# A recurrent scan: expert layer in half-precision parts, blocks of 8 steps, and VectorE's work in a step in another order

## The chip, the cores and the metric

The kernel runs on one core of one Trainium2 chip. The metric is the device time of one execution in microseconds (us); three runs of the kernel before gave 5060.59, 5070.73 and 5075.04, median 5070.73.

## The reference, cut to what matters

Four layers follow each other, each adding to `x` (8 x 256 x 512). The change touches one place: the scan in which layer 1 and the recurrent half of layer 2 run together.

```
# layer 1, recurrent half: a gated cell over 256 steps, state h of 8 x 512
gh = h @ W_hh + b_hh            # gi, the input half, was computed before the scan
r, z = sigmoid(i_r + h_r), sigmoid(i_z + h_z)
n = tanh(i_n + r * h_n)
h = (1 - z) * n + z * h
# layer 1, expert half, on every h: base product plus the adapter of the best of 8 experts
x = x + h @ W_base.T + b_base + 2 * (onehot(argmax(h @ router_W.T)) * (h @ A)) @ Bw
# layer 2, recurrent half: per step t four evaluations (Runge-Kutta) of
dq = q - q**3/3 - p + x[:, t] + tanh(q) @ coupling.T + bias
dp = 0.08 * (q + 0.7 - 0.8 * p)
q, p = clip(q_next), clip(p_next)
```

## The kernel before, in words

All work of the scan is written out step by step for every engine in the function `scan`; each engine has its own queue, in the order in which the code emits it, and engines wait for each other on semaphores. The gates (the cell of layer 1) run `LEAD` steps ahead of the oscillator (layer 2), because the oscillator needs `x` after layer 1's experts. So there are three stretches: `LEAD` steps of gates alone, then steps with both, and at the end `LEAD` steps of the oscillator alone. The expert half is done for blocks of `TL` steps; the work of a block is spread over the offsets `i` of the following steps.

A matrix product with a recurrent state is done in half precision in parts: the state as a high part (`hx`, `kx`), a scaled high part and a low part (`hl`, `kl`), the weights as `whi` and `wlo` (`chi` and `clo` for the oscillator). `products_low` (line 631) uses the low weights and the high part, `products_high` (line 634) the high weights and both other parts. The gates have three groups, reset, update and candidate (`R_`, `Z_`, `N_`). TensorE emits, per step, four evaluations of the oscillator with pieces of the gates' products between them and the expert work last:

```
evaluate(t,0)
gate_low(s,R_,0,4); gate_low(s,N_,0,2)
evaluate(t,1)
gate_low(s,N_,2,4); gate_high(s,R_,0,4); gate_high(s,N_,0,1)
evaluate(t,2)
gate_high(s,N_,1,4); gate_low(s,Z_,0,4)
evaluate(t,3)
gate_high(s,Z_,0,4); experts(s)
```

An evaluation is a ring. ScalarE takes the tanh of the state twice, as high part (line 723) and in single precision (724), scales the high part (726) and squares the state (728). TensorE does the low products; VectorE forms the low part (`low_part`, line 852); TensorE does the high products; VectorE computes the cubic term (`cubic`, 855) and the rest (`total`, through the helper `stt` at line 763) into PSUM and sums everything (`end`, 863). After the fourth evaluation it limits the state (867) before anything else goes on.

VectorE's pieces for the gates stand between these: `pre` and `arg` prepare a sigmoid's argument, `hid_n`, `reset` and `cand` the candidate, `diff`, `upd`, `state_half` (802) and `state_full` (806) the new state, `low` (770) its low part. GpSimd computes the drive of the next step (`drive`, lines 745 and 747), `E0` (752), and copies the state out (756).

The experts, in single precision: `experts` of TensorE does the router and adapter product at offsets 0 and 1 (663), 16 base products at offsets 2 to 9 (669), a transpose at 4 (672), and the adapters' second product at 10 and 11 (676). VectorE picks the expert at offsets 2 and 3 (812 to 821) and adds the result and the bias into `XT` at offset 12 (826). GpSimd's first `drive` of a block waits for that. SyncE loads two weights of the next stage after the last gate step.

Of the kernel before, what the change touches and what calls it, by code (L numbers as in the profile page):

```python
# [573 lines left out]
LEAD, TL = 29, 16  # L574

def scan(nc, K, XT, GRZ, HQ, wm, whi, wlo, chi, clo, bhn, cond_d, bias_d, wb_d, bb_d, ar_d, bw_d, wup, wdn, wup_d, wdn_d, s_pw):

    with ExitStack() as c:
# [49 lines left out]
        def _(e):  # L628
# [3 lines left out]
            def products_high(P,hi,x,m0,j):  # L632
                for kc in range(KC):
                    i=T.matmul(P[:,:,j*NB:(j+1)*NB],hi[:,kc,(m0+j)*128:(m0+j+1)*128],x[:,kc,:,:],start=False,stop=kc==KC-1,skip_group_check=True)  # L634
                return i
# [1058 lines left out]
```

## Time and profile before

| | us |
|---|---|
| median of three runs (lowest, highest) | 5070.73 (5060.59, 5075.04) |
| profiled execution, time | 5060.11 |
| profiled execution, span of the trace | 5058.5 |
| TensorE busy, share of the span | 4811.2, 95% |
| VectorE busy | 2748.1, 54% |
| ScalarE busy | 1687.5, 33% |
| GpSimd busy | 357.5, 7% |

The profile shows one execution. Busy time is the time in which an engine executes an instruction; TensorE's matmuls overlap, so a busy TensorE is not one at its peak. The share of busy time is an average over stages with different limits, and the scan is one of them. PE is TensorE, DVE VectorE, ACT ScalarE, POOL GpSimd. L723 is line 723 of the kernel.

### The profile page before, as it was taken

The page shows a single profiled execution, that of the slowest core. Times are in us where ns is not written, and L with a number is a line of the kernel's source. Part 1 is how long each engine was busy: PE and PEld are TensorE (multiplying, and loading weights), DVE is VectorE, ACT ScalarE, POOL GpSimd, SP SyncE. Part 2 cuts the span into 40 slices and gives each one's busy share as a digit, 9 for nine tenths or more (in the row PEclk, how much of TensorE's full clock was granted, in tenths as well). Part 3 has the DMA queues.
Part 4 walks back from the last instruction along what each step waited for, and adds up shares of the span by engine and source line. Part 5 has one row for each costly group of instructions (what it writes and reads, how often), then busy time and mean ns, then how long its engine had stood idle before and what let it go on. Part 6 is the DMA issues. An engine that isn't in the chain of part 4 may idle for free. (4 is left out here: it accounts for less than half of the span.)

```text
span 5058.5 us, 197415 instructions
## 1 busy us (share of the span) xinstructions
PE 4811.2 (95%) x83680; PEld 3821.2 (76%) x83680; DVE 2748.1 (54%) x15134; ACT 1687.5 (33%) x7030; POOL 357.5 (7%) x1123
## 2 busy tenths in 40 slices
PE   8999989699999999999998699999999999999999
PEld 3335654699999999999997588789999999444444
DVE  3110020488888888888888726575553342344421
ACT  1101111245555555555554322233322221233320
POOL 1100010011111111111111100000000000000000
PEclk7999989555555555555555599999989999899999
DMA  3202330000000000000001000023320000100000
GB/s 106 106 10 111 150 124 8 16 4 5 5 5 5 5 5 5 5 5 5 5 5 53 13 9 2 33 71 94 92 77 3 3 3 2 47 8 8 10 7 33
DMA packets 52292, 159.62 MB, mean 32 GB/s; under 512 B 13873, under 2 KB 14001, under 8 KB 46272
## 3 DMA queue, kind: packets, MB, share of 16 engines
q1 hardware_dynamic: 45408, 130.70, 7.7%
q8 instruction: 651, 10.67, 0.9%
q0 software_dynamic: 3712, 12.29, 0.7%
q10 hardware_dynamic: 2304, 4.20, 0.2%
q14 instruction: 217, 1.78, 0.1%
HBM read 129.63 MB, written 17.17 MB: 29 GB/s over the span
## 5 line engine op out<-in xcount | busy, mean ns | idle before, releaser
L631 PE MATMUL k_ps<-k_hx,k_wlo 128*128 128x8 f16 x16384 | 604.9, 169 | 95.5 <-ACT k_hx L723 95.0
L631 PEld LDWEIGHTS k_ps<-k_hx,k_wlo 128*128 128x128 f16 x16384 | 545.7, 105 | 135.2 <-ACT k_hx L723 111.0
L634 PE MATMUL k_ps<-k_hl,k_whi 128*128 128x16 f16 x16384 | 590.0, 174 | 2.9 <-issue 0.4
L634 PEld LDWEIGHTS k_ps<-k_hl,k_whi 128*128 128x128 f16 x16384 | 519.4, 104 | 7.4 <-issue 1.8
L631 PE MATMUL g_ps<-g_hx,g_wlo 128*128 128x8 f16 x12288 | 434.2, 168 | 47.1 <-DVE g_hx L802 41.9
L634 PE MATMUL g_ps<-g_hl,g_whi 128*128 128x16 f16 x12288 | 436.9, 174 | 4.2 <-issue 4.1
L631 PEld LDWEIGHTS g_ps<-g_hx,g_wlo 128*128 128x128 f16 x12288 | 384.9, 104 | 59.0 <-DVE g_hx L802 52.3
L634 PEld LDWEIGHTS g_ps<-g_hl,g_whi 128*128 128x128 f16 x12288 | 385.1, 104 | 4.4 <-issue 4.4
L723 ACT ACTIVATE k_hx<-k_q 128x32 f16<-128x32 f32 x768 | 176.1, 229 | 567.1 <-DVE k_q L863 564.1
L1475 DVE TENSOR_REDUCE t_NM<-t_ps 128x1 f32<-128x512 f32 x256 | 165.0, 686 | 218.3 <-PE t_ps L1341 218.3
L863 DVE TENSOR_REDUCE k_q<-k_ps 128x32 f32<-128x96 f32 x768 | 196.8, 256 | 147.6 <-PE k_ps L634 122.0
L1246 DVE TENSOR_TENSOR HQ<-p_ior,p_pm 128x2048 f32<-128x2048 f32 x61 | 139.4, 2290 | 217.0 <-PE p_sim L1065 217.0
L490 DVE TENSOR_TENSOR m_hT<-GRZ,m_ps 128x256 f32<-128x256 f32 (+1 forms) x72 | 36.6, 508 | 383.5 <-ACT GRZ L453 377.4
L1075 PE MATMUL p_dn<-wm,GRZ 128*128 128x128 f32 x2048 | 241.4, 280 | 2.0 <-ACT wm L1133 2.0
L1075 PEld LDWEIGHTS p_dn<-wm,GRZ 128*128 128x128 f32 x2048 | 235.3, 195 | 3.4 <-ACT wm L1133 2.2
L1075 PE MATMUL p_pq<-r_mem,GRZ 128*128 128x128 f32 x2048 | 236.3, 276 | 0.0
L726 ACT ACTIVATE k_hl<-k_hx 128x32 f16<-128x32 f16 x1024 | 235.1, 230 | 0.0
L1075 PEld LDWEIGHTS p_pq<-r_mem,GRZ 128*128 128x128 f32 x2048 | 230.9, 192 | 1.1
L1006 PE MATMUL p_up<-HQ,GRZ 128*128 128x256 f32 x1024 | 225.2, 382 | 1.8 <-PEq L22 1.8
L1006 PEld LDWEIGHTS p_up<-HQ,GRZ 128*128 128x128 f32 x1024 | 196.5, 192 | 29.1 <-issue 1.9
L728 ACT ACTIVATE k_sq<-k_q 128x32 f32<-128x32 f32 x1024 | 218.1, 213 | 0.0
L852 DVE CUSTOM_DVE_ANT_0 k_hl<-k_T,k_hx 128x32 f16<-128x32 f32 x1024 | 191.1, 187 | 7.9 <-ACT k_T L724 0.2
(340 smaller groups left out, 8994.4 us busy)
## 6 DMA issues: line engine op xcount, KB each, us to landing
GRZ<-expert_places SPq DMA_DIRECT2D x64, 512.0 KB, 4.9
wm<-in_w_dram SPq DMA_DIRECT2D x4, 2816.0 KB, 10.2
GRZ<-in_w_dram SPq DMA_DIRECT2D x4, 2816.0 KB, 9.8
m_w<-in_w2a_dram SPq DMA_DIRECT2D x8, 1280.0 KB, 12.6
GRZ<-in_ue_dram SPq DMA_DIRECT2D x8, 1024.0 KB, 7.9
GRZ<-in_x_nat_dram SPq DMA_DIRECT2D x4, 1024.0 KB, 10.3
XT<-in_xT_dram SPq DMA_DIRECT2D x1, 4096.0 KB, 26.9
expert_rows<-wm SPq DMA_DIRECT2D x1, 4096.0 KB, 17.3
```

The source lines that it names most:

```text
L490: V.tensor_tensor(hT[0:M,m,0:n],sA[0:M,st,0:n],ps[st*2+1][0:M,0:n],ALU.mult).then_inc(s_h,1)
L631: T.matmul(P[:,1,j*NB:(j+1)*NB],lo[:,kc,(m0+j)*128:(m0+j+1)*128],x[:,kc,:],start=(j==0 and kc==0),stop=False,skip_group_check=True)
L634: i=T.matmul(P[:,:,j*NB:(j+1)*NB],hi[:,kc,(m0+j)*128:(m0+j+1)*128],x[:,kc,:,:],start=False,stop=kc==KC-1,skip_group_check=True)
L723: A.activation(kx[:],m4(src),ACT.Tanh,scale=uq[k]).then_inc(k_hi,1)
L726: A.activation(kl[:,:,0,:],kx[:],ACT.Copy,scale=S).then_inc(k_hS,1)
L728: A.activation(sq[:],q[:,k,:],ACT.Square,scale=uq[k]).then_inc(k_sq,1)
L852: V.tensor_tensor_reduce(kl[:,:,1,:],m4(Tt[:]),kx[:],S,0.0,ALU.subtract,ALU.max,lz[:,0:1]).then_inc(k_lo,1)
L863: V.tensor_reduce(qn[:] if k==3 else q[:,k+1,:],ksum(k),AX.X,ALU.add).then_inc(k_q,1)
L1006: x=T.matmul(psu[n%2][:,(m%2)*256:(m%2+1)*256],wup[:,dd,m*128:(m+1)*128],HQ[:,dd,s*256:(s+1)*256],start=dd==0,stop=dd==3)
L1075: x=T.matmul(pso[i%2][:,dd*128:(dd+1)*128],ue[:,cc,dd*128:(dd+1)*128],Ws[i%2][:,cc,:],start=cc==0 and dd==0,stop=cc==31,skip_group_check=True)
L1246: V.tensor_tensor(B0[q] if i==0 else Bp[:,q],bc(ior[:].unsqueeze(1),[128,16,128]),bc(PM[:,i,1,q*16:(q+1)*16].unsqueeze(2),[128,16,128]),AL ...
L1475: V.tensor_reduce(NM[:,qc,hh*64+32:hh*64+33],psX[hh][:,:],AX.X,ALU.max,negate=True).then_inc(s_mx,1)
```

## The change

Blocks have 8 steps instead of 16, and the lead is 17 instead of 29. The states of a block are kept as half-precision parts (`HX`, `HL`), in the place where the gates' products read them; the single-precision state is kept for two steps (`HF`). GpSimd splits the base, router and first adapter weights into high and low half-precision parts at the start of the scan and adds the bias to `XT`. A router or base product is three half-precision products. ScalarE takes the results out of PSUM (`expert_out`), GpSimd adds them into `XT` (`results`). In a step of VectorE, the limit of the state, the parts of the update gate, the difference, the writes of the state, one operation of the oscillator (`n_Q1`) and the low part of the third evaluation stand in other places. The wait of VectorE for the expert weights ahead of the lead goes.

```diff
-LEAD, TL = 29, 16
+LEAD, TL = 17, 8
...
+        hx0=sb('g_hx0',[128,KC,NB],F16); hl0=sb('g_hl0',[128,2,KC,NB],F16); HF=sb('g_HF',[128,2,32]); HX=sb('g_HX',[128,2,KC,TL,NB],F16); HL=sb('g_HL',[128,2,2,KC,TL,NB],F16)
+        split=wm[:,3104:5696].bitcast(F16); ex=sb('l_ex',[128,KC,TL,NB])
...
             def experts(s):
                 j,i=s//TL-1,s%TL
...
+                def base(u0,u1):
+                    for u in range(u0,u1):
+                        dc,d=u//4,u%4
+                        P=pso[:,dc*TN:(dc+1)*TN]; wh=wbh[:,d,dc*128:(dc+1)*128]; wl=wbl[:,d,dc*128:(dc+1)*128]
+                        T.matmul(P,wh,hS[:,d,:],start=u==0,stop=False,skip_group_check=True)
+                        T.matmul(P,wh,lS[:,d,:],start=False,stop=False,skip_group_check=True)
+                        T.matmul(P,wl,hx[:,d,:],start=False,stop=False,skip_group_check=True)
                 if i<2:
                     if i==0:
-                        e.wait_ge(g_h,TL*(j+1))
-                        if j==0: e.wait_ge(s_lw,64)
+                        e.wait_ge(g_lo,TL*(j+1)+1)
+                        if j==0: e.wait_ge(s_sp,4)
+                        e.wait_ge(l_e,j)
                     for d in (2*i,2*i+1):
-                        x=T.matmul(psh[:,0:136],hs[:,d,:],ar[:,d,:],start=d==0,stop=d==3)
+                        T.matmul(psh[0:TN,0:136],hS[:,d,:],arh[:,d,:],start=d==0,stop=False)
+                        T.matmul(psh[0:TN,0:136],lS[:,d,:],arh[:,d,:],start=False,stop=False)
+                        x=T.matmul(psh[0:TN,0:136],hx[:,d,:],arl[:,d,:],start=False,stop=d==3)
                     if i==1: x.then_inc(l_h,1)
-                if i==2: e.wait_ge(l_x,4*j)
-                if 2<=i<10:
-                    for u in (2*(i-2),2*(i-2)+1):
-                        dc,d=u//4,u%4
-                        T.matmul(pso[:,dc*128:(dc+1)*128],wb[:,d,dc*128:(dc+1)*128],hs[:,d,:],start=u==0,stop=False,skip_group_check=True)
-                if i==4:
+                    base(i,i+1)
+                if i==2: base(2,7)
+                if i==3:
+                    base(7,11)
                     e.wait_ge(l_ht,j+1)
-                    T.transpose(pst[:,0:128],ht[:],K.ident[:]).then_inc(l_tr,1)
-                if i in (10,11):
+                    T.transpose(pst[:,0:TN],ht[:],K.ident[0:TN,0:TN]).then_inc(l_tr,1)
+                if i==4: base(11,16)
+                if i in (5,6):
                     e.wait_ge(l_hm,j+1)
-                    for dc in (2*(i-10),2*(i-10)+1):
-                        x=T.matmul(pso[:,dc*128:(dc+1)*128],bw[:,dc*128:(dc+1)*128],hm[:],start=False,stop=True,skip_group_check=True)
+                    for dc in (2*(i-5),2*(i-5)+1):
+                        x=T.matmul(pso[:,dc*TN:(dc+1)*TN],bw[:,dc*128:(dc+1)*128],hm[:],start=False,stop=True,skip_group_check=True)
...
+            def expert_out(s):
+                j,i=s//TL-1,s%TL
+                if i!=7 or j<0 or j>=NT//TL: return
+                e.wait_ge(l_o,j+1)
+                if j>0: e.wait_ge(l_x,j)
+                A.activation(ex[:].rearrange('p d t b -> p (d t b)'),pso[:,0:KC*TN],ACT.Copy,scale=US).then_inc(l_e,1)
...
-                    elif k==1: masked(s)
+                    elif k==1: masked(s); expert_out(s)
...
         @b.gpsimd
+            def results(s):
+                j,i=s//TL-1,s%TL
+                if i!=7 or j<0 or j>=NT//TL: return
+                e.wait_ge(l_e,j+1)
+                x=XT[:,:,:,j*TL:(j+1)*TL].rearrange('p d b t -> p d t b')
+                G.tensor_tensor(x,ex[:],x,ALU.add).then_inc(l_x,1)
+            e.wait_ge(s_lw,64)
+            both=wm[:,0:2592]; high,low_=split[:,0:2592],split[:,2592:5184]
+            G.tensor_scalar(both,both,SW,None,ALU.mult).then_inc(s_sp,1)
+            e.wait_ge(s_sp,1)
+            G.tensor_copy(high,both).then_inc(s_sp,1)
+            e.wait_ge(s_sp,2)
+            G.tensor_tensor(both,both,high,ALU.subtract).then_inc(s_sp,1)
+            e.wait_ge(s_sp,3)
+            G.tensor_scalar(low_,both,S,None,ALU.mult).then_inc(s_sp,1)
+            for dc in range(KC): G.tensor_scalar(XT[:,dc],XT[:,dc],bb[:,dc:dc+1],None,ALU.add).then_inc(s_bx,1)
...
+                results(t+LEAD)
...
-                elif i==12:
-                  e.wait_ge(l_o,j+1)
-                  for dc in (2*part,2*part+1):
-                    x=XT[:,dc,:,j*TL:(j+1)*TL].rearrange('p b t -> p t b')
-                    V.scalar_tensor_tensor(x,pso[:,dc*128:(dc+1)*128].rearrange('p (t b) -> p t b',b=NB),bb[:,dc:dc+1],x,ALU.add,ALU.add).then_inc(l_x,1)
...
-            e.wait_ge(s_lw,64)
...
-                e.wait_ge(k_q,t*4+k+2)
-                if k==3:
-                    e.wait_ge(k_out,t)
-                    V.tensor_scalar(q[:,0,:],qn[:],20.0/uq[0],-20.0/uq[0],ALU.min,ALU.max).then_inc(k_q0,1)
+                if k<3: e.wait_ge(k_q,t*4+k+2)
+            def limit(t):
+                e.wait_ge(k_q,t*4+5)
+                e.wait_ge(k_out,t)
+                V.tensor_scalar(q[:,0,:],qn[:],20.0/uq[0],-20.0/uq[0],ALU.min,ALU.max).then_inc(k_q0,1)
             for t in range(NT):
                 s=t+LEAD
+                if t>0:
+                    pre(s-1,Z_)
+                    limit(t-1)
+                    arg(s-1,Z_)
+                low_part(t,0)
+                if t>0: diff(s-1)
                 e.wait_ge(k_q0,t+1)
                 n_G=ch.did(stt(G0[:],p[:],-BETA*6/h,q[:,0,:]))
                 e.wait_ge(k_u,t+1)
                 n_Q=ch.did(stt(Q[:,0,:],q[:,0,:],1/3,E0[:]))
-                if t>0: pre(s-1,Z_)
-                low_part(t,0)
-                if t>0: arg(s-1,Z_)
+                if t>0: upd(s-1)
                 cubic(t,0)
-                ch.after(max(n_G,n_Q))
-                n_Q1=ch.did(stt(Q[:,1,:],G0[:],-a*EPS*h/6,Q[:,0,:]))
+                if t>0: state_half(s-1)
                 total(t,0,Q[:,0,:],n_Q)
-                if t>0: upd(s-1); state_half(s-1); state_full(s-1)
                 end(t,0)
 
+                if t>0: state_full(s-1)
...
-                low(s)
                 low_part(t,1)
+                n_Q1=ch.did(stt(Q[:,1,:],G0[:],-a*EPS*h/6,Q[:,0,:]))
+                low(s)
...
-                pre(s,R_)
                 low_part(t,2)
+                pre(s,R_)
                 arg(s,R_)
...
-                diff(s)
                 end(t,3)
+            limit(NT-1)
```

## Rows read from the trace of the kernel before

**Rows 1.** Busy time per engine (x instructions), then granted clock, DMA share and GB/s; both recurrences.

```profile
1033.00:2703.80 1670.80, 1628.64 (x51534) 1588.63 (x51534) 1453.78 (x11231) 844.81 (x5235) 222.91 (x906) 0.50 0.02 5
```

**Rows 2.** Instructions of one line: duration min/median/max in ns, first and last start in us.

```profile
L723 ACT ACTIVATE k_hx<-k_qn x256: 229/229/232, 1033.1 to 2892.7; 128x32 f16<-128x32 f32 x128
...
L802 DVE TENSOR_TENSOR g_hx<-g_m,g_n x256: 191/192/193, 911.4 to 2705.2; 128x32 f16<-128x32 f32 x128
```

**Rows 3.** Timeline (start, us, engine, line, operation), ScalarE: first tanh of three pairs of steps.

```profile
2336.05 0.23 ACT L723 ACTIVATE k_hx<-k_qn 128x32 f16<-128x32 f32 x1 [0.42 <-DVE k_qn L863]
...
2343.09 0.23 ACT L723 ACTIVATE k_hx<-k_qn 128x32 f16<-128x32 f32 x1 [0.43 <-DVE k_qn L863]
...
2004.08 0.23 ACT L723 ACTIVATE k_hx<-k_qn 128x32 f16<-128x32 f32 x1 [0.42 <-DVE k_qn L863]
...
2011.43 0.23 ACT L723 ACTIVATE k_hx<-k_qn 128x32 f16<-128x32 f32 x1 [0.42 <-DVE k_qn L863]
...
2826.74 0.23 ACT L723 ACTIVATE k_hx<-k_qn 128x32 f16<-128x32 f32 x1 [1.02 <-DVE k_qn L863]
...
2833.34 0.23 ACT L723 ACTIVATE k_hx<-k_qn 128x32 f16<-128x32 f32 x1 [1.02 <-DVE k_qn L863]
```

**Rows 4.** Timeline, one evaluation in a step without gates, and the next one's first products.

```profile
2828.73 0.59 PE L631 MATMUL k_ps<-k_hx,k_wlo 128*128 128x8 f16 x16 [0.61 <-ACT k_hx L723]
...
2829.17 0.57 PE L634 MATMUL k_ps<-k_hl,k_whi 128*128 128x16 f16 x16
...
2829.78 0.26 DVE L863 TENSOR_REDUCE k_q<-k_ps 128x32 f32<-128x96 f32 x1
...
2830.36 0.59 PE L631 MATMUL k_ps<-k_hx,k_wlo 128*128 128x8 f16 x16 [0.61 <-ACT k_hx L723]
```

**Rows 5.** Timeline, a plain step: its first evaluation, and its last sum.

```profile
2336.34 0.59 PE L631 MATMUL k_ps<-k_hx,k_wlo 128*128 128x8 f16 x16 [0.25 <-ACT k_hx L723]
...
2336.61 0.18 DVE L852 CUSTOM_DVE_ANT_0 k_hl<-k_T,k_hx 128x32 f16<-128x32 f32 x1
...
2336.95 0.58 PE L634 MATMUL k_ps<-k_hl,k_whi 128*128 128x16 f16 x16
...
2337.65 0.25 DVE L863 TENSOR_REDUCE k_q<-k_ps 128x32 f32<-128x96 f32 x1
...
2338.35 0.57 PE L631 MATMUL k_ps<-k_hx,k_wlo 128*128 128x8 f16 x16
...
2342.69 0.19 DVE L794 TENSOR_TENSOR g_d<-g_HS,g_n 128x32 f32<-128x32 f32 x1
2342.80 0.25 DVE L863 TENSOR_REDUCE k_qn<-k_ps 128x32 f32<-128x96 f32 x1
```

**Rows 6.** Timeline, TensorE: expert products, and the evaluation behind the first.

```profile
2011.32 1.25 PE L663 MATMUL l_psh<-wm,g_HS 128*128 128x136 f32 x4
2012.37 0.61 PE L631 MATMUL k_ps<-k_hx,k_wlo 128*128 128x8 f16 x16
...
2026.15 1.20 PE L669 MATMUL l_pso<-g_HS,wm 128*128 128x128 f32 x4
```

**Rows 7.** Instructions of the line that masks the chosen expert.

```profile
L821 DVE SCALAR_TENSOR_TENSOR l_ht<-l_io,l_ix,l_psh x16: 347/348/349, 990.1 to 2729.1; 128x128 f32<-128x128 f32 x16
```

**Rows 8.** Instructions of three lines of another stage: GpSimd on large tiles, VectorE beside it.

```profile
L231 POOL TENSOR_TENSOR a_wor<-a_wor x6: 1252/2370/4504, 25.1 to 40.4; 16x2048 f32<-16x2048 f32 x2, 16x1024 f32<-16x1024 f32 x2, 16x512 f32<-16x512 f32 x2
L231 POOL TENSOR_TENSOR a_wos<-a_wor x2: 718/718/718, 41.8 to 42.6; 16x256 f32<-16x256 f32 x2
...
L224 POOL MEMSET a_V<- x1: 951/951/951, 2.6 to 2.6; 128x1024 f32 x1
...
L246 DVE TENSOR_SCALAR a_CB<-a_cm,a_pc x4: 534/538/1684, 14.1 to 91.3; 128x512 f32<-128x512 f32 x4
```

**Rows 9.** Timeline, GpSimd and VectorE around the longest instruction of line 246.

```profile
29.63 6.99 POOL L231 TENSOR_TENSOR a_wor<-a_wor 16x2048 f32<-16x2048 f32 x2
...
32.73 1.68 DVE L246 TENSOR_SCALAR a_CB<-a_cm,a_pc 128x512 f32<-128x512 f32 x1
```

More of the change, by code:

```diff
@@ L587, in scan @@
         wb=wm[:,0:2048].rearrange('p (d n) -> p d n',d=4); bb=sb('l_bb',[128,4]); ar=wm[:,2048:2592].rearrange('p (d n) -> p d n',d=4); bw=wm[:,2592:3104]
-        io=sb('l_io',[128,8]); io16=sb('l_io16',[128,128]); mx=sb('l_mx',[128,1]); mk=sb('l_mk',[128,8]); ix=sb('l_ix',[128,1]); ht=sb('l_ht',[128,128]); hm=sb('l_hm',[128,128])
+        split=wm[:,3104:5696].bitcast(F16); ex=sb('l_ex',[128,KC,TL,NB])
+        wbh,wbl=[split[:,i*2592:i*2592+2048].rearrange('p (d n) -> p d n',d=4) for i in range(2)]; arh,arl=[split[:,i*2592+2048:(i+1)*2592].rearrange('p (d n) -> p d n',d=4) for i in range(2)]
+        io=sb('l_io',[128,8]); io16=sb('l_io16',[128,128]); mx=sb('l_mx',[TL*NB,1]); mk=sb('l_mk',[TL*NB,8]); ix=sb('l_ix',[TL*NB,1]); ht=sb('l_ht',[TL*NB,128]); hm=sb('l_hm',[128,TL*NB])
         kx=sb('k_hx',[128,KC,NB],F16); kl=sb('k_hl',[128,KC,2,NB],F16); Tt=sb('k_T',[128,32]); lz=sb('k_lz',[128,1]); sq=sb('k_sq',[128,32])
@@ L633, in products_high @@
                 for kc in range(KC):
-                    i=T.matmul(P[:,:,j*NB:(j+1)*NB],hi[:,kc,(m0+j)*128:(m0+j+1)*128],x[:,kc,:,:],start=False,stop=kc==KC-1,skip_group_check=True)
+                    i=T.matmul(P[:,:,j*NB:(j+1)*NB],hi[:,kc,(m0+j)*128:(m0+j+1)*128],x(kc),start=False,stop=kc==KC-1,skip_group_check=True)
                 return i
@@ L640, in gate_low @@
                 if x==R_ and j0==0: e.wait_ge(g_hi,s+1)
-                for j in range(j0,j1): products_low(gsum(x),wlo,hx,x*4,j)
+                for j in range(j0,j1): products_low(gsum(x),wlo,hxs(s),x*4,j)
             def gate_high(s,x,j0,j1):
@@ L644, in gate_high @@
                 if x==R_ and j0==0: e.wait_ge(g_lo,s+1)
-                for j in range(j0,j1): i=products_high(gsum(x),whi,hl,x*4,j)
+                for j in range(j0,j1): i=products_high(gsum(x),whi,lambda kc: hls(s)[:,:,kc,:],x*4,j)
                 if j1==KC: i.then_inc(g_mm[x],1)
@@ L651, in evaluate @@
                 e.wait_ge(k_lo,t*4+k+1)
-                for j in range(KC): i=products_high(kout[k%2],chi,kl,0,j)
+                for j in range(KC): i=products_high(kout[k%2],chi,lambda kc: kl[:,kc,:,:],0,j)
                 i.then_inc(k_mm,1)
@@ L742, in drive @@
             def drive(t):
-                if t%TL==0: e.wait_ge(l_x,4*(t//TL+1))
+                if t%TL==0: e.wait_ge(l_x,t//TL+1)
                 if t>0: e.wait_ge(k_u,t)
@@ L747, in drive @@
                 G.tensor_scalar(Ds[:],D[:],1/US,None,ALU.mult).then_inc(k_Ds,1)
+            def results(s):
[14 more added lines that the diff above has]
+            for dc in range(KC): G.tensor_scalar(XT[:,dc],XT[:,dc],bb[:,dc:dc+1],None,ALU.add).then_inc(s_bx,1)
             e.wait_ge(s_i,5)
+            e.wait_ge(s_bx,4)
+            for s in range(LEAD): results(s)
             drive(0)
@@ L764, in _ @@
             at={}
-            hrow=lambda s: HS[:,(s//TL)%2,:,s%TL,:] if s>=0 else m4(c0[:])
             def low(s):
-                if s>=NT: return
+                if s>NT: return
                 e.wait_ge(g_hS,s+1)
                 if s>0: e.wait_ge(g_h,s)
-                V.scalar_tensor_tensor(hl[:,:,1,:],hrow(s-1),S,hl[:,:,0,:],ALU.mult,ALU.subtract).then_inc(g_lo,1)
+                V.scalar_tensor_tensor(hls(s)[:,1],hrow(s-1),S,hls(s)[:,0],ALU.mult,ALU.subtract).then_inc(g_lo,1)
             def hid_n(s):
@@ L801, in state_half @@
                 ch.after(at['m'])
-                V.tensor_tensor(hx[:],m4(mm_[:]),m4(n[:]),ALU.add).then_inc(g_hi,1)
+                V.tensor_tensor(hxs(s+1),m4(mm_[:]),m4(n[:]),ALU.add).then_inc(g_hi,1)
             def state_full(s):
@@ L903, in _ @@
                 n_W=ch.did(stt(W[:,1,:],q[:,1,:],a*hh*(2-2*kap+2*kap*kap),W[:,0,:]))
+                low_part(t,2)
                 pre(s,R_)
-                low_part(t,2)
                 arg(s,R_)
```

33 lines of the change are left out of this document (18 added, 15 removed).

## The prediction

> **What bounds the kernel now.** I began with the stretch of the scan in which both recurrences run, because the change touches nothing outside the scan. There TensorE is busy for 1628.6 of 1670.8 us, at a granted clock of 0.50, the lower of its two levels, 1.2 GHz [rows 1]. That does not make its work the whole bound. Then come the ends of the stretches: the oscillator's 256 steps begin between 1033.1 and 2892.7, the gates' 256 half states are written between 911.4 and 2705.2 [rows 2]. So there are 29 lead steps (28 of them from 911.4 to 1033.1, 4.35 us each), 227 steps with both recurrences (1670.8 / 227 = 7.36 us on average) and 29 without gates.
>
> The first tanh of successive steps shows three kinds [rows 3]: 7.04 us with gates and no expert work, 7.35 us with a piece of expert work in single precision, 6.60 us without gates. To see what makes 7.04, I looked at an evaluation that nothing disturbs [rows 4]: low products at 2828.73, high products 0.44 later, VectorE's sum 0.61 after that, the next evaluation's products 0.58 later: 1.63 us, a closed ring of TensorE, VectorE and ScalarE. Four make 6.52. So a plain step loses 0.52 us. The first evaluation takes 2.01 us, from 2336.34 to 2338.35 [rows 5], which is 0.38 of it: VectorE reaches the low part only at 2336.61, because four operations stand ahead of it, so the high products start 0.61 instead of 0.44 after the low ones, and the sum at 2337.65 stands behind two writes of the state. The other 0.14 lies in the other evaluations; the difference at 2342.69, just ahead of the last sum at 2342.80, is one such place [rows 5].
>
> **The change, part by part.**
>
> *Lead.* Twelve lead steps fall away: 12 x 4.35 = 52 us gone. In return 239 steps run with gates instead of 227, and 17 without instead of 29. Blocks of 8 steps have their results at the 16th lead step (8 steps to fill, then offset 7), so the oscillator's first drive finds them.
>
> *VectorE's order.* I walk a plain step from the start of the last sum, called 0. The first evaluation's products start at 0.58 [rows 4]. The update gate's products follow the last evaluation's, at -0.61 + 0.43 = -0.18, and their result is there 0.61 later, at 0.43. VectorE's queue now has the update gate's first operation at its head: it waits until 0.43, and the limit of the state waits behind it, though the sum is ready at 0.29 (2342.80 to 2343.09 [rows 3, 5]). The gate's second operation needs the first, 0.24 later (0.67), and the low part starts at 0.78. The high products follow 0.34 later, as at 2336.61 and 2336.95 [rows 5], at 1.12, and the sum would follow at 1.73. Behind the low part VectorE now has eight operations at about 0.11 each, with the dependent pair cubic and total last: total starts at 1.58 and the sum at 1.81. So the first evaluation takes 1.81 us instead of 2.01. In the other three the low part is next in line when its tanh is ready, and the difference no longer stands before the last sum: 1.63 each. Step: 1.81 + 3 x 1.63 = 6.70 us. TensorE waits for the half state less, since sigmoid and update move forward by about 0.3.
>
> *Expert products.* They stand before the first evaluation of the next step, where TensorE is free. In the new order a piece costs nothing up to 0.51 us: products end at 0.25, and 0.25 + piece + 1.05 must not pass 1.81. Four single-precision instructions (two products) of 136 columns took 1.25 us, four of 128 took 1.20 [rows 6]: 0.05 for 32 columns, and with two passes an instruction 0.8 ns per column and pass. A half-precision product is one pass, so I estimate 0.05 us for 64 columns and 0.11 for 136. The trace has no such product. Ends: 0.027, what one of 8 or 16 columns takes (16 in 0.44 [rows 4]), and 0.12, an instruction of single precision cut to 64 columns (1.05 us from 2011.32 to 2012.37 for four [rows 6]). I take 0.05, since the passes are counted. The pieces of a block are then 0.81, 0.81, 0.75, 0.86 (with the transpose), 0.75 and two of 1.05: the last two stay single precision, and as the trace shows no narrower form here I leave them at today's price although they have half the columns. Each less 0.51: 2.51 us per 8 steps, 0.31 per step.
>
> *Routing on VectorE* now comes every 8 steps instead of every 16. In the third evaluation the low part moves ahead of the reset gate's pair, which therefore fills the slack before the sum: 0.06 is left. Two dependent operations per step in two steps (the longest 348 ns [rows 7], its width unchanged) cost some 0.28 and 0.40: 0.085 per step.
>
> *Results.* VectorE's four additions into XT go. ScalarE copies 256 columns in the second evaluation, behind its four activations; what is queued behind is the tanh of the third evaluation, over a microsecond away, and ScalarE is busy 844.8 of 1670.8 us [rows 1]. I count nothing; if that cover is gone, the copy costs up to twice a 348 ns pass. GpSimd then adds 256 elements, about 0.72 us by the row of that width [rows 8]. Behind it in its queue stands the next step's E0, which waits for p from the end of the step, over 2 us later. But it collides with VectorE: a tensor-scalar that took 534 to 538 ns took 1684 when it began at 32.73, inside GpSimd's two additions of 29.63 to 36.62, the first of 4504 ns [rows 8, 9]. Whether operations with two SBUF inputs are held likewise no row settles. If they are, the total of the second evaluation waits: about 0.5 us every 8 steps, 0.06 per step. Ends: nothing, and 0.09, the whole addition. I take 0.06.
>
> *Setting up the parts.* GpSimd scales, copies, subtracts and scales 2592 columns and adds the bias to four times 2048. By 951 ns for a fill of 1024 and 4504 for an addition of 2048 [rows 8] that is (an estimate) 7 one-input passes (2.4 or 1.9 us) and one of 5.7: 20.5 us; at the addition's rate throughout, 40.9. TensorE needs the parts at lead step 8, over 30 us on, the results later, so the work itself is covered. Held VectorE operations are not: about one passes between two GpSimd instructions, seven in a lead step look exposed, so eight instructions let 1.3 steps (5.6 us) pass in 20.5: 15 us lost. Ends: nothing, and 35. I take 15, as the held row is the only one of its kind. VectorE's own wait for the weights ahead of the lead goes; its first operation there needs the first gate products anyway, so nothing is counted.
>
> The Trainium skill, page "SBUF — State Buffer", section "Who interferes with whom", says that a VectorE instruction with two SBUF inputs does contend with a GpSimd instruction that reads SBUF, each holding the port for its whole length. By that rule the two terms stand as taken; the row above, a one-input operation, agrees with the page's lock but does not reach the two-input form.
>
> *SP.* Its two weight loads wait for the last gate step, now 17 steps (110 us) before the end instead of 29 (195): still hidden, and nothing in the scan is queued behind them.
>
> **The sum.** A step with gates: 6.70 + 0.31 + 0.085 + 0.06 = 7.155; I take 7.20, as a walk leaves small delays out. 239 x 7.20 = 1721, against 1671: +50. Without gates: 17 x 6.52 plus some 2 for the last block = 113, against 195.5 (from 2703.8 to 2892.7 + 6.6): -82.5. Lead -52, its held operations +15. Together -69.5: the profiled execution's 5060.1 (span 5058.5) becomes 4990.6. That execution lies 10.6 below the median of the three runs and 0.5 below their lowest; I add half of the distance: 4996.
>
> **Rivals.** (1) *The order gains nothing*: VectorE's queue waits at the update gate, the limit behind it, and a plain step stays at 7.04. Against it speak the two places named above. Then a piece is free up to 0.74 (one of 1.05 costs 7.35 - 7.04 = 0.31), pieces cost 0.11 per step, a step 7.34: +83 instead of +50, time 5029. Chance 0.17. (2) *GpSimd holds nothing*: 15 and 14 us less, 4967. For it: no two-input case is shown. Chance 0.22. (3) *Slower: half-precision products of 64 and 136 columns cost like instructions of single precision*, 0.12 and 0.26. Then the pieces are 1.92, 1.92, 1.83, 1.72, 1.83 and 1.05 twice, 0.97 per step instead of 0.31, +158 us: 5154. A block has 48 products of 64 and 12 of 136 columns, as much as 73.5 of 64; with 30 blocks the gain of 69.5 is gone at 0.08 us per 64 columns. Against it: nothing but two rows of rounded times stands for 0.05. Chance 0.06. (4) *What is saved is given back*: rival 1 together with GpSimd's upper ends, 5060, no change. Chance 0.05. My forecast has 0.50.
>
> A measurement tells 0.3%, 15 us, from no change. The forecast, rivals 1 and 2 are faster by more; rival 4 and an edge of rival 1 are the same; rival 3 is slower: 0.88, 0.06, 0.06. The range reaches from below rival 2 (a walk with 0.1 us less per step gives 24 more) to above rival 1: 4945 to 5040.
>
> **What would show it.** Right: first tanh of plain steps near 6.7 us apart, low part about 0.2 after the first evaluation's products, 64-column products 0.05 apart, lead of 17 steps with some steps longer while GpSimd works, then 4.3. Wrong: plain steps at 7.0; products over 0.08 apart; a lead step without a stretch; a granted clock other than 0.50 in the scan, which would change every price.

## The result and the profile after

| | before | after |
|---|---|---|
| median of 20 runs (lowest, highest), us | 5063.7 (5044.93, 5076.46) | 5049.19 (5031.08, 5063.3) |
| ratio, 95% interval | | 0.9969 [0.9957, 0.9981] |
| profiled execution: time, span | 5060.11, 5058.5 | 5050.49, 5048.7 |
| VectorE busy, ScalarE busy, GpSimd busy | 2748.1, 1687.5, 357.5 | 2746.2, 1695.4, 443.4 |

Faster by 14.5 us (0.3%, and the interval leaves out 1) instead of the 69.5 of the sum, and above the range that ended at 5040. The windows of the scan after (us, then busy time of TensorE's matmuls and weight loads, VectorE, ScalarE, GpSimd, then clock): lead, steps with gates, steps without.

```profile
910.17:1014.82 104.65, 54.70 (x1710) 51.57 (x1710) 66.21 (x217) 16.18 (x71) 45.01 (x14) 0.50 0.05 15
1014.82:2779.46 1764.64, 1726.67 (x55597) 1670.11 (x55597) 1513.64 (x11824) 896.95 (x5556) 275.87 (x984) 0.50 0.02 5
2779.46:2893.10 113.64, 75.31 (x2249) 69.04 (x2246) 88.38 (x640) 48.39 (x327) 16.71 (x66) 0.50 0.15 59
```

Against [rows 1, 2], with the scan of before counted from the arrival of its initial state at 901.83:

| stretch | before | after | difference | forecast |
|---|---|---|---|---|
| lead, to the first tanh | 131.3 | 104.65 | -26.6 | -37 |
| with gates | 1670.7 (227 x 7.36) | 1764.6 (239 x 7.383) | +94 | +50 |
| without gates | 195.5 | 113.6 | -81.9 | -82.5 |

The three differences add up to 14.6 us. The spans of the two traces differ by 9.8 only; the scan began 8.3 us later in the one after (910.17 against 901.83), and in the fourteen traces of this study, which share the code ahead of it, it begins anywhere from 902 to 919. Granted clock 0.50 in all three stretches, as before. The first tanhs of successive steps, as in [rows 3]: a step with a piece in front (7.37), a plain step (6.83), and a step without gates (6.53, 6.54).

```profile
2195.76 0.23 ACT L745 ACTIVATE k_hx<-k_qn 128x32 f16<-128x32 f32 x1 [0.37 <-DVE k_qn L897]
2203.13 0.23 ACT L745 ACTIVATE k_hx<-k_qn 128x32 f16<-128x32 f32 x1 [0.37 <-DVE k_qn L897]
...
2247.73 0.23 ACT L745 ACTIVATE k_hx<-k_qn 128x32 f16<-128x32 f32 x1 [0.37 <-DVE k_qn L897]
2254.56 0.23 ACT L745 ACTIVATE k_hx<-k_qn 128x32 f16<-128x32 f32 x1 [0.37 <-DVE k_qn L897]
...
2873.54 0.23 ACT L745 ACTIVATE k_hx<-k_qn 128x32 f16<-128x32 f32 x1 [1.02 <-DVE k_qn L897]
2880.07 0.23 ACT L745 ACTIVATE k_hx<-k_qn 128x32 f16<-128x32 f32 x1 [1.02 <-DVE k_qn L897]
2886.61 0.23 ACT L745 ACTIVATE k_hx<-k_qn 128x32 f16<-128x32 f32 x1 [1.02 <-DVE k_qn L897]
```

A plain step's first two evaluations after (compare [rows 5]): VectorE's low part is back to 0.19 behind the products and the first evaluation takes 1.82 us, from 2248.02 to 2249.84. The second, from the sum at 2249.26 to the one at 2250.98, takes 1.72, and that sum starts 0.30 behind its total. The first line is the last sum of the step before.

```profile
2247.44 0.26 DVE L897 TENSOR_REDUCE k_qn<-k_ps 128x32 f32<-128x96 f32 x1
...
2248.02 0.59 PE L638 MATMUL k_ps<-k_hx,k_wlo 128*128 128x8 f16 x16 [0.19 <-ACT k_hx L745]
...
2248.21 0.18 DVE L886 CUSTOM_DVE_ANT_0 k_hl<-k_T,k_hx 128x32 f16<-128x32 f32 x1
...
2248.96 0.19 DVE L804 SCALAR_TENSOR_TENSOR k_ps<-k_g,k_Q 128x32 f32<-128x32 f32 x1
...
2249.26 0.26 DVE L897 TENSOR_REDUCE k_q<-k_ps 128x32 f32<-128x96 f32 x1
...
2249.84 0.59 PE L638 MATMUL k_ps<-k_hx,k_wlo 128*128 128x8 f16 x16
...
2250.68 0.20 DVE L804 SCALAR_TENSOR_TENSOR k_ps<-k_g,k_Q 128x32 f32<-128x32 f32 x1
...
2250.98 0.26 DVE L897 TENSOR_REDUCE k_q<-k_ps 128x32 f32<-128x96 f32 x1
```

The lead after: GpSimd's passes over the weights and, from 936.21, the bias (two of four; the last ends at 957.96), and the VectorE operations that ran beside them.

```profile
914.87 6.78 POOL L778 TENSOR_SCALAR wm<-wm 128x2592 f32<-128x2592 f32 x1 [187.42 <-DMA l_bb<-in_bb_dram]
...
916.94 0.20 DVE L804 SCALAR_TENSOR_TENSOR g_a<-g_ps,GRZ 128x32 f32<-128x32 f32 x1 [5.61 <-PE g_ps L641]
...
917.67 3.10 DVE L826 TENSOR_TENSOR g_t<-g_r,g_hn 128x32 f32<-128x32 f32 x1
920.81 0.21 DVE L804 SCALAR_TENSOR_TENSOR g_w<-g_t,HQ 128x32 f32<-128x32 f32 x1
921.32 0.19 DVE L834 TENSOR_TENSOR g_d<-s_c,g_n 128x32 f32<-128x32 f32 x1 [0.29 <-ACT g_n L722]
...
921.72 2.34 POOL L780 CAST wm<-wm 128x2592 f16<-128x2592 f32 x1
...
924.14 5.14 POOL L782 TENSOR_TENSOR wm<-wm 128x2592 f32<-128x2592 f32 x1
924.25 5.08 DVE L846 TENSOR_TENSOR g_HF<-g_m,g_n 128x32 f32<-128x32 f32 x1
...
929.37 6.75 POOL L784 TENSOR_SCALAR wm<-wm 128x2592 f16<-128x2592 f32 x1
929.43 5.80 DVE L810 SCALAR_TENSOR_TENSOR g_HL<-g_HF,g_HL 128x32 f16<-128x32 f32 x1
...
936.21 10.87 POOL L785 TENSOR_SCALAR XT<-XT,l_bb 128x2048 f32<-128x2048 f32 x2
```

VectorE operations with two SBUF inputs, 0.19 us elsewhere, took 3.10, 5.08 and 5.80 here (1.96, 3.26, 3.35, 3.24 and 2.03 are five more): GpSimd holds them, and such a stretch is called a hold below. The first gate operation at 916.94, with one input in PSUM, took its usual 0.20 inside GpSimd's 6.78. The eight exceed 0.19 by 26.3 us together. The Trainium skill, page "SBUF — State Buffer", section "Who interferes with whom", has the lock and this exemption; the rows agree, and show the two-input case that [rows 8, 9] lacked. They do not bear out that a hold lasts for GpSimd's whole instruction, as the prediction had it: beside the subtraction it did (to 929.33, where GpSimd's record ends at 929.28), but beside the first scaling it ended at 920.77, and the two-input operations at 920.81 and 921.32 ran unheld although GpSimd's record goes on to 921.65. GpSimd's addition of the results meets VectorE in the same way, in the second evaluation of step 7 of a block (`k_Q` is held):

```profile
2242.57 0.36 ACT L735 ACTIVATE l_ex<-l_pso 128x256 f32<-128x256 f32 x1
...
2243.02 0.88 POOL L775 TENSOR_TENSOR XT<-l_ex,XT 128x256 f32<-128x256 f32 x1 [2.41 <-ACT l_ex L735]
2243.07 0.87 DVE L804 SCALAR_TENSOR_TENSOR k_Q<-k_q,k_K 128x32 f32<-128x32 f32 x1
```

### The profile page after: what moved, and what is told of

Read it like the earlier page. It is cut to its first block and busy times, and to the rows that moved or that the text cites. A ratio compares the mean times of both kernels' runs of the same rounds, so it can differ in the third digit from the quotient of the medians.

```text
span 5048.7 us, 200432 instructions
## 1 busy us (share of the span) xinstructions
PE 4823.6 (96%) x85104; PEld 3819.4 (76%) x85104; DVE 2746.2 (54%) x15135; ACT 1695.4 (34%) x7079; POOL 443.4 (9%) x1163
## 5 line engine op out<-in xcount | busy, mean ns | idle before, releaser
L638 PE MATMUL g_ps<-g_HX,g_wlo 128*128 128x8 f16 x12240 | 433.1, 168 | 31.8 <-DVE g_HX L842 31.8
L641 PE MATMUL g_ps<-g_HL,g_whi 128*128 128x16 f16 x12240 | 437.7, 174 | 12.9 <-DVE g_HL L810 12.5
L638 PEld LDWEIGHTS g_ps<-g_HX,g_wlo 128*128 128x128 f16 x12240 | 384.4, 104 | 35.8 <-DVE g_HX L842 33.8
L641 PEld LDWEIGHTS g_ps<-g_HL,g_whi 128*128 128x128 f16 x12240 | 384.8, 104 | 13.5 <-DVE g_HL L810 12.7
```

The source lines that it names most:

```text
L638: T.matmul(P[:,1,j*NB:(j+1)*NB],lo[:,kc,(m0+j)*128:(m0+j+1)*128],x[:,kc,:],start=(j==0 and kc==0),stop=False,skip_group_check=True)
```

## The experiments

Two tables first. Each entry is the median, over the gated part of one trace, of the distance from one step's first tanh to the next one's (29 or 30 steps per offset), by the offset of the gates' step in its block; the piece emitted at one offset delays the next. "Mean" is the gated stretch divided by 239. Ratios are to the kernel before, run beside each experiment; the changed kernel's own is 0.9969. `k_K`, `k_X`, `k_Q` and `k_W` are intermediate results of the oscillator, one VectorE operation each.

| kernel | 0 (plain) | 1 | 2 | 3 | 4 | 5 | 6 | 7 | mean | lead |
|---|---|---|---|---|---|---|---|---|---|---|
| after | 6.83 | 7.38 | 7.59 | 7.43 | 7.35 | 7.09 | 7.23 | 7.88 | 7.383 | 104.65 |
| e1 small addition | 6.83 | 7.37 | 7.59 | 7.43 | 7.35 | 7.09 | 7.23 | 7.23 | 7.306 | |
| e2 set-up moved | 6.83 | 7.37 | 7.59 | 7.43 | 7.35 | 7.09 | 7.23 | 7.56 | 7.341 | 80.16 |
| e3 old order | 7.04 | 7.35 | 7.35 | 7.20 | 7.32 | 7.07 | 7.20 | 7.58 | 7.301 | |
| e4 one product | 6.83 | 7.27 | 7.48 | 7.18 | 6.92 | 6.85 | 7.23 | 7.88 | 7.245 | |
| e5 total first | 6.67 | 7.28 | 7.27 | 7.08 | 7.24 | 7.04 | 7.11 | 7.73 | 7.240 | |
| e10 third only | 6.81 | 7.36 | 7.35 | 7.17 | 7.33 | 7.08 | 7.21 | 7.87 | 7.322 | |
| e12 two moves | 6.75 | 7.30 | 7.51 | 7.35 | 7.27 | 7.02 | 7.15 | 7.82 | 7.315 | |
| e8 direct | 6.68 | 7.27 | 7.27 | 7.08 | 7.31 | 6.99 | 7.12 | 7.34 | 7.174 | 80.07 |

The four evaluations of a step, from sum to sum on VectorE, medians again:

| kernel | plain step | step 4 (a piece of base products and the transpose) |
|---|---|---|
| e3 (old order) | 1.89, 1.74, 1.71, 1.70 | 2.27, 1.63, 1.71, 1.71 |
| after | 1.82, 1.72, 1.65, 1.64 | 2.33, 1.72, 1.65, 1.64 |
| e5 | 1.76, 1.64, 1.63, 1.63 | 2.33, 1.63, 1.63, 1.63 |

**e1: what GpSimd's addition costs.** It leaves out most of the addition of the results.

```diff
-G.tensor_tensor(x,ex[:],x,ALU.add).then_inc(l_x,1)
+G.tensor_tensor(x[:,0:1,0:1,:],ex[:,0:1,0:1,:],x[:,0:1,0:1,:],ALU.add).then_inc(l_x,1)
```

> GpSimd's addition of a block's results is cut from 256 columns to 8, so that XT lacks most of the experts' result; every wait stays. Theory (GpSimd's addition holds VectorE's operations with two SBUF inputs): the step of offset 7, 7.88 us between first tanhs after the change, falls to the 7.23 us of offset 6, the price of the products in front of it; 0.65 x 30 blocks = 19 us less. Rival (ScalarE's copy of 256 columns, or the products of offset 6, make that step long): it stays at 7.8 to 7.9, and the time with it.

Measured: 5037.42 us in one run. Step 7 falls from 7.88 to 7.23 and no other step moves: the hold costs 0.65 us in each of 30 blocks; the gated stretch is 18.5 us shorter (1746.1).

**e2: GpSimd idle in the lead.** ScalarE and VectorE split the weights in four chunks of 648 columns; the bias goes in with ScalarE's copy of the results, four instructions.

```diff
-G.tensor_scalar(both,both,SW,None,ALU.mult).then_inc(s_sp,1)
...
+A.activation(ch_(both,i),...,ACT.Copy,scale=SW).then_inc(s_sp,1)
+V.scalar_tensor_tensor(ch_(both,i),ch_(both,i),SW,ch_(highs,i),ALU.mult,ALU.subtract).then_inc(s_df,1)
```

> The weights are split in four chunks of 648 columns by ScalarE (high and low parts) and VectorE (the rest), each chunk behind the last operation of a lead step; the bias goes into ScalarE's copy of the results; GpSimd does nothing in the lead. Theory (GpSimd's eight instructions hold VectorE there): the lead, 104.6 us after the change from the first VectorE operation to the oscillator's first tanh, shortens to 79 to 82, its steps at 4.3 each from the second on; the kernel gains 23 to 26 us. Rival (the long first steps come from TensorE's stall at the start of the scan and from waiting for the weights): the lead stays at 100 or more.

Measured: 5018.07, ratio 0.9902 [0.9873, 0.9932]. Its lead:

```profile
913.67:993.83 80.16, 54.30 (x1710) 51.33 (x1710) 42.47 (x221) 21.80 (x83) 2.40 (x6) 0.51 0.06 22
```

The lead is 24.5 us shorter than that of the changed kernel, and all but one of its steps take 4.31 or 4.32, where those of the changed kernel begin with 17.43, 10.16 and 6.15 (from half state to half state). So the holds cost 24.5 us (or somewhat more, if the work moved to ScalarE and VectorE costs the lead anything), where the sum had 15. Step 7 fell too, to 7.56: the addition now comes later and holds an operation of the third evaluation (1.98 instead of 1.65 us) and none of the second (1.72 instead of 2.38).

**e3: VectorE's order of before, all else as changed.**

```diff
-    pre(s-1,Z_); limit(t-1); arg(s-1,Z_); low_part(t,0); diff(s-1)
+    n_G=...; n_Q=...; pre(s-1,Z_); low_part(t,0); arg(s-1,Z_); cubic(t,0); n_Q1=...
...
-    state_full(s-1); n_B=...; n_C=...; low_part(t,1); n_Q1=...; low(s)
+    n_B=...; n_C=...; low(s); low_part(t,1)
...
-    low_part(t,2); pre(s,R_); arg(s,R_); cubic(t,2)
+    pre(s,R_); low_part(t,2); arg(s,R_); cubic(t,2)
```

> Only VectorE's order in a step goes back to that of the kernel before; blocks of 8, half-precision parts, lead 17 and the results by ScalarE and GpSimd stay. Theory (the order is worth 0.2 us in a plain step, and part of that is lost where products stand in front of the first evaluation, since the old order hides 0.65 to 0.74 us of them and the new 0.51): offset 0 goes from 6.83 to 7.04, offsets 4 and 5 change by 0.05 or less, the mean step with gates from 7.38 to 7.42 or 7.48, 10 to 25 us more in all. Rival (the order pays in every step alike): the mean rises by 0.2, 50 us more. Rival (the order pays nothing): the mean stays at 7.38.

Measured: 5030.52, ratio 0.9931 [0.9907, 0.9955]. The theory fell: with the old order the change is faster, not slower. The plain step does go back to 7.04, but steps 2 and 3 are 0.24 and 0.23 shorter than with the new order and step 7 is 0.30 shorter; the others differ by 0.03 at most. Part of step 7 is the hold of GpSimd's addition, which costs the second evaluation 0.48 us in the old order and 0.66 in the new one. The new order costs 19.7 us of the gated stretch (1764.6 - 1744.9).

**e5: another order, with the totals of the first two evaluations earlier,** the first `k_W` in the first evaluation, and the routing operations (the two by which VectorE picks the expert) apart from each other. The total of the fourth evaluation also moves up, ahead of the limit of `p` (not in the lines below).

```diff
-n_W=ch.did(stt(W[:,0,:],...))  # second evaluation
+n_W=ch.did(stt(W[:,0,:],...))  # first evaluation
-n_K=...; n_X=...; cubic(t,1); n_Q2=...; total(t,1,Q[:,1,:],n_Q1)
+cubic(t,1); n_C=...; total(t,1,Q[:,1,:],n_Q1); n_K=...; n_X=...; n_Q2=...
-arg(s,R_); cubic(t,2); ...; experts(s,0); experts(s,1); end(t,2)
+experts(s,0); cubic(t,2); arg(s,R_); ...; experts(s,1); end(t,2)
```

> VectorE's order again: the operation that writes the last part into PSUM (total) moves ahead of what nobody waits for in the first and second evaluations, and the two routing operations go into gaps between dependent operations. Theory (a plain step of 6.83 is bound by VectorE: the total comes late in the queue of the second evaluation, 10 operations after its sum, and the sum follows 0.30 after the total): a plain step falls to 6.63 to 6.70, the routing steps (offsets 2 and 3, 7.59 and 7.43) by 0.2 to 0.4, the mean from 7.38 to 7.18 or 7.28, 25 to 45 us less. Rival (TensorE's products and their results bound the plain step): offset 0 stays at 6.8.

Measured: 5014.82, ratio 0.9907 [0.9877, 0.9937]. The plain step is 6.67, the routing steps lose 0.32 and 0.35, the second evaluation is back at 1.64.

**e4: the price of the products.** Two of the three products of each base unit are left out.

```diff
-T.matmul(P,wh,lS[:,d,:],start=False,stop=False,skip_group_check=True)
-T.matmul(P,wl,hx[:,d,:],start=False,stop=False,skip_group_check=True)
```

> Leaves out two of the three products of layer 1's base weights (the part with the low half of the state and the part with the low half of the weights), so the 16 units of a block issue 16 instead of 48 instructions on TensorE; router and second adapter product stay. Theory: a 64-column half-precision product costs 0.0515 us and TensorE has 0.51 us free in a step, so by offset in the block: step 1 from 7.38 to 7.28 us, step 2 from 7.59 to 7.49, step 3 (piece 0.773 to 0.26, routing stays) from 7.43 to 7.17, step 4 (piece 1.03 to 0.62) from 7.35 to 6.94, step 5 (0.773 to 0.26) from 7.09 to 6.83; mean gated step 7.38 to 7.24, about 5015 us. Rival: the loaded steps are long because of VectorE's order, not of TensorE's work: steps 4 and 5 stay within 0.05 of 7.35 and 7.09 and the time stays near 5045 us.

Measured: 5012.58 in one run; steps 1 to 5 at 7.27, 7.48, 7.18, 6.92 and 6.85 against 7.28, 7.49, 7.17, 6.94 and 6.83 expected. Price (0.0515 us for 64 columns) and free time (0.51) hold; the loaded steps are TensorE's.

**e7: the new order on the kernel before.** Its loop takes the place of the one in `scan`; nothing else changes.

> The kernel before (blocks of 16, lead 29, single-precision products, results added by VectorE) with the changed kernel's order of VectorE and nothing else. Theory now: the new order gains only where TensorE carries no piece: the plain step goes from 7.04 to 6.83 us, steps with a piece stay where they are and the routing steps get slower by 0.2 to 0.3; over 227 gated steps that is 5/16 x 0.21 less and 2/16 x 0.25 more, about 8 us, and 2 us in the ungated steps: 5045 to 5065 us against 5062 of before. Rival, the prediction's term: 0.34 us in every gated step, 77 us, about 4985 us.

Measured: 5064.77, ratio 0.9997 [0.998, 1.0015]. Plain steps 6.85 instead of 7.04, steps with a piece 7.33 instead of 7.30, the routing steps 7.62 and 7.69 instead of 7.38 and 7.45, the step with the results 8.59 instead of 8.36. By itself the new order brings nothing.

**e10: the routing pair alone** (the last two lines of e5's diff).

> The changed kernel with the two routing operations of steps 2 and 3 no longer side by side between total and sum of the third evaluation: the first stands between the two dependent operations of the reset gate, in a gap where VectorE waits for a result of its own, the second stays. Theory: the pair costs because both wait for results of VectorE itself; steps 2 and 3 fall from 7.59 and 7.43 us by 0.15 to 0.25 each, others unchanged, 9 to 15 us: about 5037 us. Rival: VectorE is simply full there and every operation counts; steps 2 and 3 stay within 0.05.

Measured: 5043.44, ratio 0.994 [0.9917, 0.9962]; step 2 7.35, step 3 7.17, 0.24 and 0.26 less. The third evaluation of a routing step in the changed kernel: total, the two routing operations, sum 0.54 behind the total.

```profile
2207.72 0.20 DVE L804 SCALAR_TENSOR_TENSOR g_a<-g_ps,GRZ 128x32 f32<-128x32 f32 x1
2207.95 0.19 DVE L804 SCALAR_TENSOR_TENSOR g_ar<-g_ps,g_a 128x32 f32<-128x32 f32 x1
...
2208.27 0.20 DVE L804 SCALAR_TENSOR_TENSOR k_ps<-k_g,k_Q 128x32 f32<-128x32 f32 x1
...
2208.67 0.22 DVE L855 SCALAR_TENSOR_TENSOR l_mk<-l_psh,l_mx,l_io 64x8 f32<-64x8 f32 x1
2208.81 0.24 DVE L897 TENSOR_REDUCE k_q<-k_ps 128x32 f32<-128x96 f32 x1
```

The gate's dependent pair stands 0.23 apart instead of 0.11, with nothing between, and the routing pair follows later. In e10 the first routing operation fills that gap.

**e9 and e11: the second evaluation, one move each.** e9 is the second pair of lines of e5's diff (without `n_C`, which stays), e11 its first pair, with `k_W` behind the total.

> The changed kernel with cubic and total of the second evaluation moved ahead of three operations that nobody waits for there (k_K, the first k_X, the third k_Q); nothing else. Theory: in the changed kernel the second sum starts 0.30 us after the total, which has ten operations between itself and the first sum; moved up by 0.3 it no longer decides, the sum then waits only for its place behind the operations that moved, some 0.08 earlier: plain step 6.83 to 6.75 us, the same 0.08 in every step with gates, 19 us: about 5030 us. Rival: the second evaluation waits for TensorE and not for the total; plain step stays at 6.83 and the time at that of the change, 5045 to 5050 us.

> The changed kernel with one VectorE operation (the first k_W, which nobody needs before the third evaluation) moved from the end of the second evaluation into the 0.30 us between total and sum of the first; nothing else. Theory now: the second evaluation is as long as VectorE's own instructions in it (thirteen from sum to sum, of which the changed kernel brought two over from the first); with one fewer it falls from 1.72 to 1.63 or 1.64 us in every step with gates, the first stays at 1.82, plain step 6.83 to 6.74 us, some 20 us in 239 steps: 5025 to 5032 us. Rival: the first evaluation is as full and takes the 0.1 us instead: plain step 6.83 and 5045 to 5052 us.

Measured: e9 5060.5, ratio 0.999 [0.9972, 1.0008], plain step 6.86; e11 5046.06, ratio 0.997 [0.995, 0.999], plain step 6.82. Neither theory held, and the reasons of the rivals do not stand in the rows either: e11's first evaluation stays at 1.81, and in e9 the second evaluation became longer. First the sums and what precedes the second in e9, then in e11:

```profile
2250.76 0.26 DVE L897 TENSOR_REDUCE k_q<-k_ps 128x32 f32<-128x96 f32 x1
...
2251.98 0.20 DVE L804 SCALAR_TENSOR_TENSOR k_ps<-k_g,k_Q 128x32 f32<-128x32 f32 x1
...
2252.42 0.19 DVE L804 SCALAR_TENSOR_TENSOR k_W<-k_q,k_AP 128x32 f32<-128x32 f32 x1
2252.52 0.25 DVE L897 TENSOR_REDUCE k_q<-k_ps 128x32 f32<-128x96 f32 x1
```

```profile
2247.41 0.26 DVE L897 TENSOR_REDUCE k_q<-k_ps 128x32 f32<-128x96 f32 x1
...
2248.82 0.20 DVE L804 SCALAR_TENSOR_TENSOR k_ps<-k_g,k_Q 128x32 f32<-128x32 f32 x1
2249.12 0.26 DVE L897 TENSOR_REDUCE k_q<-k_ps 128x32 f32<-128x96 f32 x1
```

In e9 the total is long past and the sum follows the operation ahead of it by 0.10 (evaluation 1.76); in e11 the operation is gone and the sum stands 0.30 behind the total (1.71). Two bounds lie side by side, and each edit met the other.

**e12: both moves.**

> e9 and e11 together: in the second evaluation cubic and total move ahead of three operations, and the first k_W moves out into the first evaluation. Theory now: a sum starts at the latest of three times, 0.30 us behind its total, 0.10 us behind the operation ahead of it in VectorE's queue, and TensorE's end (1.63 us from sum to sum). e9 met the second, e11 the first; with both moved the total stands near 1.22 and the last operation near 1.55 us behind the first sum, and the second evaluation falls from 1.72 to 1.63 to 1.66 us in every gated step: plain step about 6.76, 14 to 21 us in 239 steps, 5028 to 5036 us. Rival: something else in that evaluation keeps it at 1.72 or above, and the time stays at 5045 to 5052 us.

```profile
2248.52 0.26 DVE L897 TENSOR_REDUCE k_q<-k_ps 128x32 f32<-128x96 f32 x1
...
2249.74 0.20 DVE L804 SCALAR_TENSOR_TENSOR k_ps<-k_g,k_Q 128x32 f32<-128x32 f32 x1
...
2250.07 0.19 DVE L804 SCALAR_TENSOR_TENSOR k_Q<-k_q,k_K 128x32 f32<-128x32 f32 x1
2250.18 0.25 DVE L897 TENSOR_REDUCE k_q<-k_ps 128x32 f32<-128x96 f32 x1
```

Measured: 5036.05, at the upper edge of what was expected, ratio 0.9949 [0.9931, 0.9968]. Second evaluation 1.66, plain step 6.75, gated stretch 1748.2, 16.5 us less than after. The two moves that separately bring nothing bring this together.

**e6 and e8: the repairs together.** e6 is e2 and e5 in one kernel. e8 also lets VectorE add the results straight from PSUM in four pieces, and ScalarE puts the bias on `XT` in the lead.

```diff
-G.tensor_tensor(x,ex[:],x,ALU.add).then_inc(l_x,1)
+stt(x,pso[:,dc*TN:(dc+1)*TN].rearrange('p (t b) -> p t b',b=NB),US,x).then_inc(l_x,1)
```

> The set-up moved off GpSimd (as in e2) together with the order that ends the cubic total earlier (as in e5). Theory: the two touch different stretches and add: lead 80 us instead of 104.5, gated step 7.24 less some 0.03 for the later results (step 7 at 7.45), 4980 to 4992 us. Rival: they overlap or the run's earlier phases move by as much, and the time stays above 5003 us (as one of them alone).

> e6 with the results of a block added by VectorE straight from PSUM in four pieces of 64 columns, each in a gap of the step, in place of ScalarE's copy and GpSimd's 256-column add; the bias goes onto the input in eight ScalarE instructions of 1024 columns in steps 6 to 13 of the lead. Theory: the 0.87 us during which GpSimd's add holds VectorE go, VectorE has room for four adds of some 0.15 us: step 7 falls from some 7.45 to 7.15 us, 9 us in 30 blocks, lead unchanged at 80 us: 4970 to 4985 us, 5 to 12 below e6. Rival: VectorE has no room in that step, the four adds push its sums back by their 0.6 us and step 7 stays at 7.4 or above: e6's time or more.

Measured: e6 4985.79, ratio 0.9841 [0.9818, 0.9864]; e8 4971.09, ratio 0.9813 [0.9789, 0.9837], the fastest of the study. The stretches of e8:

```profile
914.41:994.48 80.07, 54.15 (x1710) 51.27 (x1710) 43.21 (x225) 29.38 (x86) 1.37 (x5) 0.50 0.07 23
994.48:2709.03 1714.55, 1702.73 (x55597) 1656.30 (x55597) 1495.11 (x11944) 887.32 (x5526) 241.03 (x953) 0.50 0.02 5
2709.03:2821.80 112.77, 74.89 (x2245) 68.74 (x2245) 90.31 (x644) 48.06 (x326) 17.58 (x65) 0.50 0.15 59
```

The terms add. Step 7 goes from e6's 7.53 to 7.34, not to the 7.15 expected: the four additions fall two each into the third and the fourth evaluation, which take 1.75 and 1.74 there instead of 1.63.

## Why the prediction was wrong, step by step

The direction and the trade of lead steps for gated ones were right; the sum was 55 us too good. The largest part, 31 us, is the plain step; then come the expert pieces (12), the holds in the lead (10) and the hold of the results (5), with 3 us the other way for routing.

- **Plain step, "1.81 + 3 x 1.63 = 6.70".** The first evaluation came out at 1.82 as walked, but by luck: its total starts 1.52 behind the last sum and not 1.58 (2247.44 to 2248.96), and its sum 0.30 behind the total and not 0.23; the two misses cancel. The step that failed is "1.63 each" for the others: the change moves the full write of the state and `n_Q1` out of the first evaluation into the second, and I costed them at nothing there. The second evaluation has no room on VectorE: 1.72. With 0.03 in the other two and 0.01 in the first, 0.13 x 239 = 31 us. e9, e11 and e12 show the two bounds that it meets. That it is these two operations which fill it is told from the order and not shown by a run that moves them alone; e3, which undoes the whole order, has 1.63 there in step 4, against 1.72.
- **Total to sum.** The walk took 0.23 (1.58 to 1.81); the changed kernel has 0.30 in the first three evaluations of a plain step, which is what its second evaluation (1.72) waits for beside its place in the queue.
- **Expert pieces, 0.31 per step.** The model held (e4). The first evaluation, against the plain step's 1.82, is longer by 0.54, 0.54, 0.26, 0.51, 0.26, 0.39 and 0.39: 2.89 per block, 0.36 per step. The rows of TensorE give the reason: router products 0.11 apart as estimated, but 0.25 from the last of them to the first base product; base products 0.05 apart; the piece with the transpose takes 1.03 in all, against 0.86; and four single-precision instructions of 64 columns take 0.88 from the first to what follows, against 1.05 assumed.

```profile
1901.38 0.32 PE L679 MATMUL l_psh<-wm,g_HL 128*64 128x136 f16 x1
1901.50 0.32 PE L680 MATMUL l_psh<-wm,g_HX 128*64 128x136 f16 x1
1901.75 0.23 PE L669 MATMUL l_pso<-g_HL,wm 128*128 128x64 f16 x1
1901.80 0.24 PE L670 MATMUL l_pso<-g_HL,wm 128*128 128x64 f16 x1
...
1937.79 1.09 PE L692 MATMUL l_pso<-l_hm,wm 128*128 128x64 f32 x4
1938.67 0.61 PE L638 MATMUL k_ps<-k_hx,k_wlo 128*128 128x8 f16 x16
```

- **Routing, 0.085 per step:** 0.07 measured (third evaluations of 1.89 and 2.01 for 1.65). **Results, 0.06:** 0.65 per block, 0.08 per step.
- Together 6.83 + 0.36 + 0.07 + 0.08 = 7.34 and 0.04 for single steps above their median: 7.38 instead of 7.20, 44 us in 239 steps. The 0.045 that the sum had added for small delays covers the last of these.
- **Lead, "I take 15":** 24.5 by e2. The estimate of GpSimd's passes failed first: it took a one-input pass at 0.93 ns per column from [rows 8], and only the cast ran at that (2.34 us for 2592); the scalings took 6.78 and 6.75, 2.6 ns per column, and the four bias passes 5.4 each: 43 us in all instead of 20.5. The rule for the loss was off the other way, for 43 us less its 1.3 steps (5.6) would have been 37: beside the scalings an operation is let go 0.9 us before GpSimd's record ends (920.77 against 921.65), beside the bias passes some 1.7 us before (939.97 against 941.65), and those behind it run unheld.
- **Rivals.** (2), that GpSimd holds nothing, and (3), that products cost like single precision, are ruled out by the rows above and e4. (1), that the order gains nothing, was right in its effect and wrong in its reason: the plain step does not stay at 7.04, but what it gains is lost where a piece, a routing pair or the results load the step (e3, e7). Steps with a long piece could not gain much from it: by step 4, whose piece takes 1.03 us of TensorE, the old order has 0.75 free behind its 7.04 and the new one 0.51 behind its 6.83, and the two end at 7.32 and 7.35. (4), all given back, was nearest in time.

So the change gains 26.6 us in the lead and 81.9 without gates and gives 94 back in the gated stretch. Three losses can be won back: 24.5 us of holds of the set-up (in the lead), 18.5 of the hold of the results and 19.7 of its order of VectorE against the old one. The last two overlap, since 0.30 us per block of the order's loss lies in the step with the results. e6 and e8 get most of this back.

## What to carry to other kernels

An operation moved out of one part of a tightly scheduled ring is not free in the part that receives it: walk that part too, operation by operation, against every bound (TensorE, the dependent pair, the queue itself), since one move can fail only because a second bound lies beside the first. And price a gain per kind of step: what a plain step gains a step that TensorE fills does not. Work put on an idle GpSimd beside VectorE was priced here by how long VectorE's two-input operations stand still, not by GpSimd's own time.

## What the hardware showed that I had not expected

- GpSimd's multiplication by a constant took 6.78 us for 2592 columns and its cast of as many 2.34, both with one input; beside the multiplication VectorE was let go after 5.9 of the 6.78.
- In all fourteen traces, of 1024 evaluations each, no sum of VectorE starts less than 0.288 us behind the total that it reads from PSUM (rows of e11 above: 0.30), while operations that read no fresh result follow each other at about 0.10.
- In TensorE's records the step from the last router product (stationary operand of 64 columns) to the first base product (128 columns; 1901.50 to 1901.75) took 0.25 us, where products of either kind follow each other at 0.11 and 0.05. No run tells which of the things that change there takes the time.
